# Projection, layer norms, quantisation and feed-forward of a cross-attention block, run as one pipeline over pairs of query tiles

## What was changed

The two functions `project_and_normalise` and `feed_forward` are replaced by one, `finish`, that carries pairs of tiles through all of it as a software pipeline. In step n, pair n+3 is projected and takes the moments of its first layer norm, pair n+2 takes those of the second, pair n+1 is normalised, quantised and turned, and pair n goes through the GELU's quantisation and the second linear layer; there are 11 steps. The loops are unrolled. The layer norms use `bn_aggr` for one tile and a short run of small operations for a pair, with one square root per step on ScalarE. The normalisation itself moves from VectorE to ScalarE, as does the eviction of the second linear layer's result.

The block quantisation takes three long passes instead of four: the maximum, a multiplication that writes int8, and a multiplication back. Its small operations on the block maxima take tensors of constants instead of immediate numbers. The division of the attention output by the softmax's sum moves from VectorE to GpSimd, and the scale of the values is multiplied into the rows of Wp once. `Wp` and the vectors are loaded at the beginning of attention; the tiles of `x` are loaded in four pieces at the start of `finish`, between the weights.

The removed lines are the two functions shown above, so that the diff is cut to the core of what is added.

```diff
+def attention(nc, A, arena, q_dram, k_dram, v_dram, scales, v_scale, attn, zinv, wp, vectors, wp_loaded):
...
+            act.dma_start(wp[:], A.wp.rearrange("(j p) n -> p j n", p=P)).then_inc(wp_loaded, 16)
+            for i, dram in enumerate((A.bp, A.ln_w, A.ln_b)):
+                act.dma_start(vectors[:, i, :], dram.partition_broadcast(P)).then_inc(wp_loaded, 16)
...
+def finish(nc, A, identf, ident, arena, attn, zinv, v_scale, wp, vectors, wp_loaded, weights, out):
...
+    x1 = view(NT * C).rearrange("p (t c) -> p t c", c=C)
+    resid = view(NT * C // 2, BF16).rearrange("p (t c) -> p t c", c=C)
...
+        def tiles_of(n):
+            return [2 * n + i for i in range(2)] if 0 <= n < PAIRS else [None, None]
+        STEPS = range(-LEAD, PAIRS)
...
+            for i in range(4):
+                sp.dma_start(x1[:, 4 * i:4 * i + 4, :], A.x[4 * i * P:(4 * i + 4) * P, :].rearrange(
+                    "(t p) c -> p t c", p=P)).then_inc(x_loaded[i], 16)
+                if i == 0:
+                    sp.dma_start(w1T, w1_dram).then_inc(w1_loaded, 16)
+                    sp.dma_start(parts, bias_dram).then_inc(parts_loaded, 16)
+                if i == 1:
+                    sp.dma_start(w2T, w2_dram).then_inc(w2_loaded, 16)
...
+            def scale_heads(k):
+                after_first(pool, aT_ready, k - 1)
+                by_row = zinv[:].rearrange("p (h t) -> p t h", t=NT)[:, k, :]
+                nc.gpsimd.tensor_tensor(scaled[:, k % 2, :].rearrange("p (h d) -> p h d", d=HD),
+                                        attn[:, k, :].rearrange("p (h d) -> p h d", d=HD),
+                                        over(by_row, HD), ALU.mult).then_inc(scaled_ready, 1)
...
+                if k % 4 == 0:
+                    pool.wait_ge(x_loaded[k // 4], 16)
+                nc.gpsimd.tensor_tensor(x1[:, k, :], x1[:, k, :], bp, ALU.add).then_inc(xb_ready, 1)
...
+            def finish_output(t):
+                pool.wait_ge(y_rounded, t + 1)
+                after_first(pool, o_stored[t % 2], 16 * (t // 2))
+                nc.gpsimd.tensor_tensor(o[:, t % 2, :], x1[:, t, :], y[:, t % 2, :], ALU.add).then_inc(o_ready, 1)
...
+            for n in STEPS:
+                for k in tiles_of(n + 1):
+                    if k is not None:
+                        affine(k)
+                for k in tiles_of(n + LEAD + 1):
+                    if k is not None:
+                        scale_heads(k)
+                        add_bias(k)
+                for t in (2 * n - 1, 2 * n):
+                    if 0 <= t:
+                        finish_output(t)
+            finish_output(NT - 1)
...
+            def up(t):
+                if t is None:
...
+                pe.wait_ge(hT_copied, t + 1)
+                for n in range(NB):
+                    after_first(pe, pre_ready, NB * t + n - 1)
+                    nc.tensor.matmul(ps_u[:, n % 2, :], ones[:], parts[:, n * BANK:(n + 1) * BANK],
...
+                    for j in range(CC):
+                        last = nc.tensor.matmul(ps_u[:, n % 2, :], hT[:, t % 2, j, :],
+                                                w1[:, j, n * BANK:(n + 1) * BANK], start=False, stop=(j == CC - 1))
+                    last.then_inc(up_ready, 1)
...
+            def down(t):
...
+                pe.wait_ge(gq_ready, t + 1)
+                for i in range(2):
+                    after_first(pe, gT_copied, 2 * t + i - 1)
+                    for j in range(8 * i, 8 * i + 8):
+                        last = nc.tensor.transpose(ps_g[:, i, j - 8 * i, :], gq[:, t % 2, j * P:(j + 1) * P], ident[:])
+                    last.then_inc(gT_ready, 1)
+                after_first(pe, y_taken, t)
+                nc.tensor.matmul(ps_y[:], ones[:], parts[:, F:F + C], start=True, stop=False)
+                for i in range(2):
+                    pe.wait_ge(gT_copied, 2 * t + i + 1)
+                    for j in range(8 * i, 8 * i + 8):
+                        last = nc.tensor.matmul(ps_y[:], gT[:, t % 2, j, :], w2[:, j, :],
+                                                start=False, stop=(j == FC - 1))
+                last.then_inc(y_ready, 1)
...
+            for n in STEPS:
+                x_tiles, h_tiles, g_tiles = tiles_of(n + LEAD), tiles_of(n + 1), tiles_of(n)
+                if n == -1:
+                    pe.wait_ge(set_up, 6)
+                    pe.wait_ge(w1_loaded, 16)
+                    pe.wait_ge(parts_loaded, 16)
+                if n == 0:
+                    pe.wait_ge(w2_loaded, 16)
+                up(g_tiles[1])
+                project(x_tiles[0])
+                turn_heads(x_tiles[1])
+                down(g_tiles[0])
+                turn_hidden(h_tiles[0])
+                up(h_tiles[0])
+                project(x_tiles[1])
+                turn_heads(tiles_of(n + LEAD + 1)[0])
+                down(g_tiles[1])
+                turn_hidden(h_tiles[1])
...
+            def residual(k):
...
+                act.wait_ge(small_ready, k // 2 + 1)
+                nc.scalar.activation(resid[:, k, :], x1[:, k, :], ACT.Identity, scale=rstd[:, i, s:s + 1],
+                                     bias=shift[:, i, s:s + 1]).then_inc(resid_ready, 1)
...
+            def hidden(k):
...
+                act.wait_ge(small_ready, k // 2 + 2)
+                after_first(act, h_ready, k - 1)
+                nc.scalar.activation(hf[:, k % 2, :], resid[:, k, :], ACT.Identity, scale=rstd[:, i, s:s + 1],
+                                     bias=shift[:, i, s:s + 1]).then_inc(hf_ready, 1)
...
+                    act.wait_ge(up_ready, NB * t + n + 1)
+                    nc.scalar.activation(pre[:, t % 2, n * BANK:(n + 1) * BANK], ps_u[:, n % 2, :],
+                                         ACT.Copy).then_inc(pre_ready, 1)
+                act.wait_ge(pre_ready, NB * t + NB)
+                after_first(act, gq_ready, t - 1)
+                nc.scalar.activation(g[:, t % 2, :], pre[:, t % 2, :], ACT.Gelu_apprx_tanh).then_inc(g_ready, 1)
...
+            def roots(i):
+                act.wait_ge(var_ready, i + 1)
+                nc.scalar.activation(root[:, i % 2, :], var_eps[:, i % 2, :], ACT.Sqrt).then_inc(root_ready, 1)
...
+            for j in range(CC):
+                nc.scalar.activation(wp[:, j, :], wp[:, j, :], ACT.Copy, scale=v_column[:, j:j + 1]).then_inc(wp_scaled, 1)
...
+            for n in STEPS:
+                x_tiles, r_tiles, h_tiles, g_tiles = (tiles_of(n + lead) for lead in (LEAD, 2, 1, 0))
+                take(g_tiles[1])
+                for s in range(2):
+                    hidden(h_tiles[s])
+                for s in range(2):
+                    residual(r_tiles[s])
+                copy_heads(x_tiles[1])
+                copy_gated(g_tiles[0])
+                take_output(g_tiles[0])
+                copy_hidden(h_tiles[0])
+                take(h_tiles[0])
+                copy_heads(tiles_of(n + LEAD + 1)[0])
+                copy_gated(g_tiles[1])
+                take_output(g_tiles[1])
+                copy_hidden(h_tiles[1])
+                if n + LEAD <= PAIRS:
+                    roots(n + LEAD)
...
+            def quantise(blocks_in, bytes_out, blocks_out, n, out_free):
+                p, v, f, e = power[:, 0:n], inverse[:, 0:n], floor[:, 0:n], exponent[:, 0:n]
+                blocks = lambda ap: ap.rearrange("p (b k) -> p b k", k=MX)
+                steps.then_wait(nc.vector.tensor_reduce(p, blocks(blocks_in), AX.X, ALU.max, apply_absolute_value=True))
+                steps.then_wait(nc.vector.tensor_tensor(p, p, f, ALU.max))
+                steps.then_wait(nc.vector.tensor_tensor(p.bitcast(I32), p.bitcast(I32), e, ALU.bitwise_and))
+                steps.then_wait(nc.vector.tensor_tensor(v.bitcast(I32), p.bitcast(I32), e, ALU.bitwise_xor))
+                steps.then_wait(nc.vector.scalar_tensor_tensor(blocks(bytes_out), blocks(blocks_in), 32.0, over(v, MX),
+                                                               ALU.mult, ALU.mult))
+                out_free()
+                return nc.vector.scalar_tensor_tensor(blocks(blocks_out), blocks(bytes_out), 1.0 / 64.0, over(p, MX),
+                                                      ALU.mult, ALU.mult)
...
+            def round_output(t):
...
+                after_first(dve, o_ready, t - 1)
+                nc.vector.tensor_tensor(y[:, t % 2, :], yc[:, t % 2, :], resid[:, t, :], ALU.add).then_inc(y_rounded, 1)
+            def add_projection(k):
...
+                dve.wait_ge(xb_ready, k + 1)
+                dve.wait_ge(p_ready, k + 1)
+                nc.vector.tensor_tensor(x1[:, k, :], ps_p[:], x1[:, k, :], ALU.add).then_inc(x1_ready, 1)
+                dve.wait_ge(x1_ready, k + 1)
+                steps.then_wait(nc.vector.bn_stats(stats[:, k % 2, :], x1[:, k, :]))
+                nc.vector.bn_aggr(mv[:, k // 2 % 2, k % 2, :], stats[:, k % 2, :]).then_inc(steps_sem, 1)
+                steps.value += 1
+            def moments_of_residual(k):
```

(243 more changed lines are left out.)

236 lines of the change are left out of this document (40 added, 196 removed).

## The program it belongs to

```python
x = x + xattn(layernorm(x), ctx, Wq, bq, Wkv, bkv, Wp, bp)   # 16 heads of 32; q, k, v and the softmax fake-quantised to 8 bits
                                                             # out = einsum('bhqk,bhkd->bhqd', attn, v); return out @ Wp + bp
x = x + ffn(layernorm(x), ln_w, ln_b, W1, b1, W2, b2)

def ffn(inputs, ...):                   # 512 -> 2048 -> 512
    x = residual = bf16_round(inputs)
    h = bf16_round(layernorm(x) * ln_w + ln_b)
    h = mx_linear(h, W1, b1)            # mx_quant(x) @ mx_quant(W1) + b1, rounded to bf16
    h = mx_gelu(h)                      # tanh form, rounded to bf16
    h = mx_linear(h, W2, b2)
    return bf16_round(residual + h)

def mx_quant(x):                        # blocks of 32 that share an exponent
    scale = exp2(floor(log2(amax)) - 6)
    return clip(round(xb / scale), -128, 127) * scale
```

## Where the time went without the edit

| | us |
|---|---|
| median of 3 runs (2998.63 to 3011.79) | 3005.73 |
| the profiled execution | 3017.33 |
| its span | 3015.4 |
| the last attention output has been taken | at 2604.8 of the span |

### Its profile

How to read it: one execution, slowest core, us unless ns; L and a number is a source line. 1 busy time by engine, 2 the same in 40 slices (tenths; PEclk the granted TensorE clock), 3 DMA queues, 4 the chain that set the end, 5 groups by cost and what they waited for, 6 DMA issues and landing times. The chain is left out here.

```text
span 3015.4 us, 59845 instructions
## 1 busy us (share of the span) xinstructions
PE 2263.8 (75%) x20016; PEld 1189.9 (39%) x20016; DVE 2591.9 (86%) x3720; ACT 1931.8 (64%) x1722; POOL 1393.5 (46%) x1772
## 2 busy tenths in 40 slices
PE   0469999966787888888777778787788887650686
PEld 0235555523444444444434434444444444320233
DVE  8666666658999999999989989999999999559797
ACT  1114444427888888888878888787888888410353
POOL 0001111115665766666747657566566676534001
PEclk9699999977878777767867777777777778685898
DMA  6112333248999999999999999999999999810000
GB/s 232 66 45 94 122 104 122 91 112 155 178 190 195 172 201 194 182 194 188 185 175 177 201 172 185 190 171 192 189 174 204 194 182 181 202 34 0 7 24 25
DMA packets 1420750, 444.82 MB, mean 148 GB/s; under 512 B 1377576, under 2 KB 1392936, under 8 KB 1417936
## 3 DMA queue, kind: packets, MB, share of 16 engines
q1 hardware_dynamic: 1312688, 403.93, 66.4%
q10 hardware_dynamic: 107904, 39.09, 7.1%
HBM read 80.41 MB, written 43.77 MB: 41 GB/s over the span
## 5 line engine op out<-in xcount | busy, mean ns | idle before, releaser
L783 DVE TENSOR_SCALAR_CACHE_REDUCE arena<-a_ps_s 128x1281 f32<-128x1281 f32 (+1 forms) x1280 | 1829.0, 1489 | 99.0 <-PE a_ps_s L731 62.4
L835 ACT ACTIVATE arena<-arena,a_bias,a_row_scale 128x3328 uint8<-128x3328 f32 (+1 forms) x512 | 1559.8, 3047 | 314.9 <-POOL a_bias L897 270.0
L731 PE MATMUL a_ps_s<-arena,a_q_rep 96*128 96x512 bf16 (+2 forms) x3840 | 1241.5, 446 | 344.4 <-DVE arena L783 316.4
L744 PEld LDWEIGHTS a_ps_o<-a_v_head,a_nT 128*128 128x128 f16 x13056 | 526.6, 103 | 350.6 <-issue 203.5
L905 POOL CAST a_nT<-arena 128x1664 int16<-128x1664 uint8 x256 | 401.8, 1569 | 530.5 <-DMA arena<-arena 503.5
L731 PEld LDWEIGHTS a_ps_s<-arena,a_q_rep 96*128 (+1 forms) x3840 | 316.2, 110 | 789.3 <-DVE arena L783 436.7
L744 PE MATMUL a_ps_o<-a_v_head,a_nT 128*128 128x32 f16 x13056 | 519.6, 184 | 86.2 <-POOL a_nT L906 68.7
L906 POOL CAST a_nT<-arena 128x1664 int16<-128x1664 uint8 x256 | 402.8, 1573 | 0.0
L470 POOL TENSOR_TENSOR kv_parts<-kv_rest,kv_parts 128x512 bf16<-128x512 f32 (+1 forms) x51 | 59.0, 1156 | 577.6 <-ACT kv_parts L585 577.6
L498 PE MATMUL kv_ps_k<-wkv,kv_ctxT 128*128 128x512 f32 (+1 forms) x408 | 185.0, 596 | 0.0
L498 PE MATMUL kv_ps_v<-wkv,kv_ctxT 128*128 128x512 f32 (+1 forms) x408 | 183.4, 592 | 0.0
(11 more groups left out here) (162 smaller groups left out, 2024.3 us busy)
## 6 DMA issues: line engine op xcount, KB each, us to landing
arena<-k_parts_transposed ACTq DMA_DIRECT2D x48, 400.2 KB, 5.2
k_parts_transposed<-kv_stage SPq DMA_DIRECT2D x10, 1920.0 KB, 7.9
kv_ctx<-in_ctx_dram SPq DMA_DIRECT2D x10, 1280.0 KB
v<-arena SPq DMA_DIRECT2D x10, 1280.0 KB
arena<-in_L_ffn_W_dram SPq DMA_DIRECT2D x2, 4096.0 KB, 20.6
a_v_raw<-v ACTq DMA_DIRECT2D x32, 208.0 KB
a_q_rep<-q_transposed ACTq DMA_DIRECT2D x48, 128.0 KB, 5.9
a_v_raw<-v ACTq DMA_DIRECT2D x16, 384.0 KB
```

The costliest lines, as they stand in the source:

```text
L731: last = nc.tensor.matmul(ps_s[:, b, n0:n0 + w], q, k_parts[0:3 * HD, slot, start[c] + n0:start[c] + n0 + w], start=True, stop=True)
L744: last = nc.tensor.matmul(ps_o[:, u, 0:HD], nT[:, u, j, :], v_head[:, v_slot, j, :], start=(j == 0), stop=(j == KT - 1))
L783: nc.vector.tensor_scalar(s_row[:, u, start[c]:start[c] + size[c]], ps_s[:, (u + c) % 2, 0:size[c]], 1.0, None, ALU.mult, ALU.max, accum_o ...
L835: nc.scalar.activation(out, s_row[:, u, keys_of_half[half]], ACT.Exp, scale=row_scale[:, u, 0:1], bias=bias[:, u:u + 1], accum_out=zsum[:, ...
```

## A guess before measuring

VectorE was taken to bound the kernel behind attention. Full steps of 252 us, filling about 62, the last 27 and ends 12 gave 353 us against 410, 57 less: 2950 us, range 2915 to 2990.

## Measured

Faster: a run takes 3.0% less time than it did.

| | before | after |
|---|---|---|
| median us (4 runs each) | 3008.6 | 2917.1 |
| ratio, 95% interval | | 0.9697 (0.9663 to 0.9731) |
| span of the profiled execution, us | 3015.4 | 2917.4 |
| last eviction of attention starts at, us | 2604.6 | 2594.9 |
| from there to the end, us | 410.8 | 322.5 |

The kernel is 3% faster. The end of attention lies between 2594.9 and 2609.5 us in the profiles of this study, whatever stands behind it, so stretches are compared from that point on: 88 us are gained there. Each stretch is read from one profiled execution; how far the stretches of one kernel scatter was not measured, and the times of the kernel after scatter over 13 us (2908.1 to 2920.8). Ratios are taken against runs of the kernel before made alongside, whose median lies between 3008.6 and 3019.6 us.

A forecast was written before the change was run, and what follows sets the result against it.

The forecast's parts named there:

- VectorE bounds the stretch and a full step takes 36 us: Behind attention: VectorE's 30 us per pair plus 6 us for the closing loop make up each full step.
- the loop that closes a step: Each step's last quantisation, turn, copy, square root with table load, normalisation and GpSimd's two passes: 6 us added.
- TensorE needs 27.5 us per pair and stays under VectorE: Per tile, feed-forward matmuls 9.6 us and projection with turns about 4.1: 27.5 us per pair at the high clock.
- The rival outcome: Every step waits on the loop, TensorE's clock falls to 0.50, eight steps take 440 us: about 3095 us; slower, chance 0.07.
- the pipeline has seven full steps, and that filling and draining cost about 100 us: Behind attention: seven full steps of 36 are 252 us, three filling steps about 62, the last 27, the ends 12.
- the load of Wp at the front is a 10 us wait that goes away: Front of the stretch behind attention: the change removes the load of Wp, 10.0 us of waiting.
- one long pass fewer is a term of its own: Quantisation on VectorE: the change removes one of four long passes of 2.29 us per tile.

## Review

### Why the prediction was right, and too cautious

**The outcome and its main cause.** The kernel went from 3008.6 to 2917.1 us where 2950 was forecast. The stretch behind attention fell by 88 us, from 410.8 to 322.5, because VectorE, which sets its pace, has 78 us less to do there (315 to 237) and fills its waits with the work of other pairs. The two parts were taken apart with a kernel that has all of the change's instructions, but runs projection, hidden rows and feed-forward one after the other, the feed-forward in an order made for it: its stretch took 372.3 us. So 50 us came from carrying pairs of tiles through all stages at once, and 38 us from all the rest of the change. VectorE's busy time does not show the first part: it is 229 us in the staged form and 237 in the pipeline. What differs is the rest, 143 us against 86. With the projection alone moved ahead of everything else, the stretch was already 31.5 us longer.

Three things limit this split. By the ratios to the kernel before, 0.9817 in the staged form and 0.9697 in the pipeline, it is 36 us for the pipeline and 55 for the rest, so which part is larger stays open; that both are real does not, as the intervals lie apart. The hidden rows of the staged form kept the pipeline's order and took 90 us for 52 us of VectorE's work; a better order for them was not tried, so the pipeline's share may be smaller still. And the 38 us are not lighter instructions alone: the feed-forward gave 21 of them (207.7 to 186.6 us), the hidden rows 6, and projection and statistics 11, where the earlier load of Wp and the vectors also counts. The parts help each other as well: the quantisation with three passes put alone into the kernel before gave 28 us for 55 us less work, while doing one long pass twice in the pipeline cost 49 for 59.

**That VectorE bounds the stretch and a full step takes 36 us: right.** The prediction added 30 us of VectorE work and 6 us for the loop that closes a step; the trace shows 30.3 busy in 36.5. That the first number agrees is partly luck: the plain durations come to about 26.5 us, not 30, and 3.7 us more, which the prediction did not have, are VectorE instructions that run long while GpSimd works (below). The 6 us are two waits, 2.6 us for GpSimd's normalised rows and 2.4 us for the square root behind ScalarE's table load, and about a microsecond of gaps; the prediction had named the loop, without rows for the 6.

**That TensorE needs 27.5 us per pair and stays under VectorE: right.** It was busy 28.7 to 29.9 us in the full steps. The rival outcome, a clock that falls as TensorE waits on the loop and a kernel of 3095 us (2605, eight steps of 55, and 50 more that it does not name), did not come: the granted clock was 0.91 to 0.95 in the full steps, while it is 0.50 where, in the staged form, hidden rows are quantised by themselves and TensorE works 9 of 90 us.

**That the pipeline has seven full steps, and that filling and draining cost about 100 us: wrong, and this is the step that failed.** The pairs run out earlier in the front of the pipeline than in its back. Only four steps do everything, at 36.3 to 36.5 us. The next takes 34.6: it projects the last pair, but GpSimd has no further rows to prepare for the projection. Then come 32.4, with nothing left to project, and 25.5, without the second norm's statistics and the square root. The seven steps took 238 us instead of 252. Filling took 55 us and the last step with the drain 29, 84 together, where 62, 27 and 12 had been summed. These 14 and 17 us are the difference between the 353 us that the prediction had for the stretch and the 322.5 that it took.

**That the load of Wp at the front is a 10 us wait that goes away: right.** The row that it read has GpSimd waiting 10.0 us for the last of the four loads issued there, a vector of the layer norm that follows Wp. From the last eviction of attention to the first matmul of the projection it was 13.8 us before (2604.6 to 2618.4) and 5.0 us after (2594.9 to 2599.9). VectorE's division moved away from the same place, and no run separates the two.

**That one long pass fewer is a term of its own: right, for most of it, only inside the pipeline.** In the kernel before, with the three-pass quantisation alone, half of the 55 us came back as waits, and 20 of these 27 us are the wait for the second linear layer, 7.0 us before and 27.3 us then. A sum of removed instructions would have promised all 55 us.

### What to carry to other kernels

Here an engine that looked like the bound, VectorE at 76 of 80 us busy in the feed-forward, became one of several as soon as it was relieved, and the next wait took half of the gain (28 us for 55). In the pipeline across stages, which has other tiles' work to put into each wait, most of a pass reached the end (49 us for 59). Before summing removed work, look at what each stage would wait for next. In counting steps of a pipeline, go through the filling and the draining step by step: here the filling, the draining and the steps that lack a part were 30 us of error. And before a price is put on a pipeline, give each stage of the staged form it is compared with an order of its own.

### What the runs showed of the hardware

VectorE and GpSimd hold each other up. These rows of the timeline of the kernel after (start, us, engine, line) are of one step, first GpSimd, then VectorE:

```profile
2765.91 2.35 POOL L1095 TENSOR_TENSOR f_hf<-f_hf,vectors 128x512 f32<-128x512 f32 x1 [11.30 <-ACT f_hf L1231]
2768.34 1.26 POOL L1098 TENSOR_TENSOR f_h<-f_hf,vectors 128x512 bf16<-128x512 f32 x1
2769.56 1.27 POOL L1095 TENSOR_TENSOR f_hf<-f_hf,vectors 128x512 f32<-128x512 f32 x1
2770.90 1.29 POOL L1098 TENSOR_TENSOR f_h<-f_hf,vectors 128x512 bf16<-128x512 f32 x1
2776.34 1.45 POOL L1091 TENSOR_TENSOR arena<-arena,vectors 128x512 f32<-128x512 f32 x1
```

```profile
2764.83 2.29 DVE L1311 SCALAR_TENSOR_TENSOR f_gq<-f_g,f_power 128x2048 bf16<-128x2048 int8 x1
2769.70 0.69 DVE L1304 TENSOR_REDUCE f_power<-f_h 128x16 f32<-128x512 bf16 x1 [2.57 <-POOL f_h L1098]
2771.10 1.13 DVE L1307 TENSOR_TENSOR f_inverse<-f_power,f_exponent 128x16 int32<-128x16 int32 x1
2772.26 1.52 DVE L1308 SCALAR_TENSOR_TENSOR f_h<-f_h,f_inverse 128x512 int8<-128x512 bf16 x1
2776.58 0.68 DVE L1342 TENSOR_TENSOR arena<-f_ps_p,arena 128x512 f32<-128x512 f32 x1
```

GpSimd's first multiplication starts while VectorE's long pass runs and takes 2.35 us where the next takes 1.27; the long pass ends at 2767.1, 1.2 us after that start. Then it is the other way round: an operation on 16 values takes 1.13 us and ends as GpSimd's addition does, at 2772.2, and a pass over 512 takes 1.52 us. In the next step, with GpSimd idle, they take:

```profile
2821.75 0.17 DVE L1307 TENSOR_TENSOR f_inverse<-f_power,f_exponent 128x16 int32<-128x16 int32 x1
2821.96 0.69 DVE L1308 SCALAR_TENSOR_TENSOR f_h<-f_h,f_inverse 128x512 int8<-128x512 bf16 x1
```

The maximum, and the addition that reads one input from PSUM, take the same 0.69 us with GpSimd at work. The Trainium skill (SBUF — State Buffer, "SBUF: two separate sides") says that a VectorE operation with two inputs in SBUF and a GpSimd operation that reads SBUF exclude each other for the whole instruction. By that rule the trace agrees in both directions.

What this costs was not tested by a run, but two neighbouring steps of the trace show its size. In the step that starts at 2795.9 us VectorE has the same 45 instructions as in the one ahead, GpSimd 6 for 10, none of them under the hidden rows' two multiplications of the first tile. VectorE is busy 27.8 us instead of 30.3 and the step takes 34.6 instead of 36.5. TensorE has four matmuls fewer there, too, so the 2 us are an estimate.

The int8 passes, one written from bf16 and one read back to bf16, took 2.29 us over 2048 elements, the same as the float32 passes that they replaced.
